# Turning layer-norm tiles a unit later, folding the slot bias into phi, and projecting some keys and values behind the mixture's last block

## What was changed

1. In the first three attentions TensorE turns, and ScalarE keeps, tile k-3 of the mixture's tail where it was k-2; the tail's last step moves a unit on.
2. Keys of groups 2 and 3 and values of group 2 of layers 1 and 2 have buffers of their own and are projected behind the last expert block of the mixture before ("late"), ahead of the tail; they leave the units.
3. The first group's bf16 queries are copied by VectorE, a quarter at a time, instead of by GpSimd in one piece.
4. The slot bias: since a normed row sums to zero, the weights' first feature row is subtracted from all rows of phi (GpSimd, eight pieces, in units 16 to 23 of the third attention), the first row is then overwritten with the bias, and the first feature of the turned tile with ones. The bf16 bias matmul, its parts and their way over memory are gone.

```diff
@@ ln_keep (ScalarE)
+        if s == Soft.s:
+            a.activation(self.xnT[:, 0, b * P:(b + 1) * P], bank[:, 0:P], ACT.Identity, scale=self.not_first,
+                         bias=self.ident[:, 0:1]).then_inc(*self.astep.up())
+            a.activation(self.xnT[:, 1, b * P:(b + 1) * P], bank[:, P:2 * P], ACT.Copy).then_inc(...)
+            return
@@ tail_pe and tail_act of Begin and Moe
-        if lo <= k - 2 < hi:
-            self.c.ln_turn(0, k - 2)
+        if lo <= k - 3 < hi:
+            self.c.ln_turn(0, k - 3)
@@ SmallAttention.order_projections
             self.carried = [x for x in self.projections(1) + self.projections(0) if x[1] != "q"]
+            self.late = [x for x in self.projections(2) + self.projections(3) if x[1] == "k" or x[:2] == (2, "v")]
...
-            todo = [... if (i, kind, m) not in self.carried]
+            todo = [... if (i, kind, m) not in self.carried + self.late]
@@ tail_steps
-        steps = (2, 1, 2, 1) + (1,) * 8
+        steps = (2, 1, 2, 1) + (1,) * 9
@@ dve_project
+        if (g, kind) == (0, "q"):
+            for i in range(4):
+                v.wait_ge(*self.first_copies[g, bi, i])
+                v.tensor_copy(self.qb4[0][:, bi, i, :], self.q4[0][:, bi, i, :]).then_inc(...)
@@ new, with its like for PE, ACT and POOL; Moe calls each at the end of its own engine's steps
+    def late_dve(self):
+        if self.late:
+            self.tail.late_may_begin(self.c.nc.vector, self.late_end)
+        for x in self.late:
+            self.dve_project(x)
+    def late_may_begin(self, engine, end):
+        buffers = -(-(end - self.behind.carry_end) // (BYTES[F32] * self.wide))
+        last = max(i for i in range(self.blocks) if i % self.nw < buffers)
+        engine.wait_ge(*self.downed.at(self.steps.index(("routed", last)) + 1))
@@ Soft.ahead_pool, called behind each unit of the third attention
+        g, n = self.c.nc.gpsimd, u - 16
+        if n in (0, 4):
+            g.wait_ge(*self.phi_loaded.at(2 + n // 4))
+        if 0 <= n < 8:
+            cs = slice(n % 2 * 512, (n % 2 + 1) * 512)
+            part = self.phi[:, n % 4 // 2, n // 4 * SLOTS // 2:(n // 4 + 1) * SLOTS // 2][:, cs]
+            g.tensor_tensor(part, part, self.phi_first[:, cs], ALU.subtract).then_inc(...)
@@ Soft.pe_logits
         for k in range(KD):
-            t.matmul(c.banks[j], ..., self.phi[:, k, cs], start=k == 0, stop=False)
-        t.matmul(c.banks[j], c.onesb[0:3, 0:P], self.phib[:, cs], start=False, stop=True).then_inc(...)
+            mm = t.matmul(c.banks[j], ..., self.phi[:, k, cs], start=k == 0, stop=k == KD - 1)
+        mm.then_inc(*self.logits_made.up())
@@ Soft.sp
+        q.wait_ge(*self.phi_less_first.at(8))
+        q.dma_start(self.phi[0:1, 0, :], c.d["phi_b"]).then_inc(*self.bias_row_loaded.up())
```

More of the change, by code:

```diff
@@ L70, in __init__ @@
         self.sixteens = self.sb("sixteen_of_64", [P, 4])
+        self.not_first = self.sb("all_but_first", [P, 1])
         self.gates = self.sb("gates", [P, 8])
@@ L212, in dve @@
         v.tensor_reduce(c.sixteens, c.ident.rearrange("p (c i r) -> p i c r", c=2, i=4), AX.XY, ALU.add).then_inc(*c.consts.up())
-        v.wait_ge(*c.consts.at(13))
+        v.tensor_scalar(c.not_first, c.ident[:, 0:1], -1.0, 1.0, ALU.mult, ALU.add).then_inc(*c.consts.up())
+        v.wait_ge(*c.consts.at(14))
         v.wait_ge(*c.gates_set.at(1))
@@ L222, in act @@
         a.activation(c.gates, c.gates, ACT.Tanh).then_inc(*c.gates_set.up())
-        a.wait_ge(*c.consts.at(13))
+        a.wait_ge(*c.consts.at(14))
     def load_x(self, b):
@@ L266, in tail_pe @@
     def tail_pe(self, k, lo, hi):
-        if lo <= k - 2 < hi:
-            self.c.ln_turn(0, k - 2)
+        if lo <= k - 3 < hi:
+            self.c.ln_turn(0, k - 3)
     def tail_act(self, k, lo, hi):
-        if lo <= k - 2 < hi:
-            self.c.ln_keep(0, k - 2)
+        if lo <= k - 3 < hi:
+            self.c.ln_keep(0, k - 3)
     def pool_more(self):
@@ L305, in __init__ @@
             self.bq, self.bk, self.bv, self.gbo, self.bq4 = earlier.bq, earlier.bk, earlier.bv, earlier.gbo, earlier.bq4
-            self.ones2, self.kT, self.v2, self.kb = earlier.ones2, earlier.kT, earlier.v2, earlier.kb
+            self.ones2 = earlier.ones2
+            self.kT, self.v2, self.kb = earlier.kT[0:2], earlier.v2[0:2], earlier.kb[0:2]
         else:
@@ L318, in __init__ @@
         self.carry_end = c.at
+        self.kT = self.kT + [t("late_keys_T", [P, KD, self.tok]) for _ in range(2)]
+        self.kb = self.kb + [t("late_keys_bf16", [P, KD, self.tok], BF16) for _ in range(2)]
+        self.v2 = self.v2 + [t("late_values_of_two_heads", [P, self.group, HEADS, 32])]
+        self.late_end = c.at
         if mask:
@@ L329, in __init__ @@
         self.o_col = [t("attn_outT", [P, KD, P]) for _ in range(2)]
-        self.tables = 2 if earlier else 6
+        self.tables = 3 if earlier else 7
         sig = c.named
@@ L337, in __init__ @@
         self.q_kept, self.k_kept, self.v_kept = sig("queries"), sig("keys"), sig("values")
-        self.q_rough = sig("queries_bf16")
+        self.q_first, self.q_rough = sig("first_queries_bf16"), sig("queries_bf16")
+        self.first_copies = {}
         self.scored, self.maxed = sig("scores_for_max"), sig("row_maxima")
@@ L358, in order_projections @@
         if self.layer == 0:
-            self.carried, self.first = [], self.projections(0)
+            self.carried, self.late, self.first = [], [], self.projections(0)
         else:
             self.carried = [x for x in self.projections(1) + self.projections(0) if x[1] != "q"]
+            self.late = [x for x in self.projections(2) + self.projections(3) if x[1] == "k" or x[:2] == (2, "v")]
             self.first = [x for x in self.projections(0) if x[1] == "q"]
@@ L367, in order_projections @@
             slots = later if g else at_first
-            todo = [(slots[kind][m], (i, kind, m)) for i, kind, m in self.projections(g + 1) if (i, kind, m) not in self.carried]
+            todo = [(slots[kind][m], (i, kind, m)) for i, kind, m in self.projections(g + 1) if (i, kind, m) not in self.carried + self.late]
             for slot, x in sorted(todo):
                 self.behind[2 * self.group * g + slot].append(x)
-        order = self.carried + self.first + [x for u in range(units) for x in self.behind[u]]
+        order = self.carried + self.late + self.first + [x for u in range(units) for x in self.behind[u]]
         self.place_of = {x: i for i, x in enumerate(order)}
@@ L418, in pe_scores_for_max @@
         if b % self.group == 0:
-            t.wait_ge(*self.q_rough.at(self.count_of[g, "q", m]))
+            t.wait_ge(*(self.q_rough.at(self.count_of[g, "q", m] - KD) if g else self.q_first.at(m + 1)))
             t.wait_ge(*self.keeper((g, "k", m)))
@@ L430, in pe_scores_for_max @@
                 r = slice(64 * j, 64 * j + 64)
-                mm = t.matmul(c.banks[j][:, i * P:(i + 1) * P], self.qb4[g % 2][r, m, i, ts], self.kb[g % 2][r, m, ts],
+                mm = t.matmul(c.banks[j][:, i * P:(i + 1) * P], self.qb4[g % 2][r, m, i, ts], self.kb[g][r, m, ts],
                               start=not self.mask and i == 0, stop=True, skip_group_check=True)
@@ L448, in pe_scores_for_exp @@
             r = slice(64 * j, 64 * j + 64)
-            mm = t.matmul(c.banks[2 + j].rearrange("p (h q) -> p h q", h=4), self.kT[g % 2][r, m, ts], self.q4[g % 2][r, m, :, ts],
+            mm = t.matmul(c.banks[2 + j].rearrange("p (h q) -> p h q", h=4), self.kT[g][r, m, ts], self.q4[g % 2][r, m, :, ts],
                           start=False, stop=True, skip_group_check=True)
@@ L470, in pe_times_v @@
                     h = 8 * m + 2 * j + ab
-                    w = self.ones2[:, ab, :] if part else self.v2[g % 2][:, bi, h, :]
+                    w = self.ones2[:, ab, :] if part else self.v2[g % 3][:, bi, h, :]
                     mm = t.matmul(c.banks[o][32 * j:32 * j + 32, cols], w, self.probs[u % 2][:, j // 2, 2 * (j % 2) + ab, :],
@@ L485, in pe_out_project, with late_pe @@
         c.freed[i] = c.of_tile(c.ln_var, self.s + 1, b)
+    def late_pe(self):
+        for x in self.late:
+            self.pe_project(x)
     def carry_pe(self, g):
@@ L495, in pe @@
             if x[1:] == ("q", 0):
-                for k in range(self.group + 2):
+                for k in range(self.group + 3):
                     self.tail.tail_pe(k, 0, self.group)
@@ L528, in act_project @@
         a.wait_ge(*self.projected.at(self.place_of[x] + 1))
+        if kind == "k":
+            a.activation(self.kb[g][:, m, :], bank, ACT.Identity, bias=self.bk[:, m:m + 1]).then_inc(*c.astep.up())
+            a.activation(self.kT[g][:, m, :], bank, ACT.Identity, bias=self.bk[:, m:m + 1]).then_inc(*self.k_kept.up())
+            return
         if g >= 2:
             a.wait_ge(*self.shifted.at(2 * (g - 1) * self.group))
[L531 to L534, removed]
         for i in range(4):
@@ L537, in act_project @@
```

(69 more changed lines are left out.)

5 lines of the change are left out of this document (2 added, 3 removed).

## What the kernel has to compute

```
for n in range(4):
    x = x + tanh(g_xattn[n]) * attention_n(layernorm(x), ctx)   # 0: plain, 1: with relative bias and mask, 2: plain, 3: wide heads
    x = x + tanh(g_ffn[n]) * ffn_n(layernorm(x))                # 0: top-1 of 8 experts, 1: top-2 of 8 + shared, 2: soft mixture, 3: product keys

# ffn_2, the soft mixture, per tile of tokens
logits = x @ phi_w.T + phi_b            # 2048 slots = 64 experts x 32
D = softmax(logits over an expert's slots); C = softmax(logits over experts)
X_tilde = D.T @ x;  Y = C @ expert(tanh(norm(X_tilde)))
```

## The kernel as it stood

| | |
|---|---|
| median of three runs | 2356.72 us (2356.42 to 2361.83) |
| the profiled execution | 2353.06 us, span 2351.6 us, granted clock 0.942 |
| busy | PE 2090.6 us (89%), DVE 1243.2 (53%), ACT 736.7 (31%), POOL 508.7 (22%) |
| chain that ended last | PE 78%, DVE 10%, issue 4%, POOL 4%, ACT 3%, DMA 2% |
| turning of normed tiles, L137 PE | 57.8 us busy; idle before 115.7 us, of it 105.9 for x_normed L162 |
| logits and bias in the soft mixture | L1732 128.1 us busy, L1733 24.6 us busy (64 matmuls) |
| scores for the maxima of the first unit, second attention | 2.10 us of waiting for POOL's bf16 queries (L687) |

### Its profile

One profiled execution on the slowest core, in us unless ns is written; L12 is line 12 of the kernel. 1 busy time (PEld: TensorE's weight loads), 2 busy tenths in 40 slices (PEclk: granted clock), 3 DMA queues, 4 the chain that ended last, 5 costly groups with the idle time before them and its releaser, 6 DMA issues.

```text
span 2351.6 us, 39168 instructions
## 1 busy us (share of the span) xinstructions
PE 2090.6 (89%) x15625; PEld 1528.2 (65%) x15625; DVE 1243.2 (53%) x2705; ACT 736.7 (31%) x1465; POOL 508.7 (22%) x737
## 2 busy tenths in 40 slices
PE   6898799867989999985897899988999999998887
PEld 3455688733559999963553355567876777775587
DVE  3565122256784222235566977757743545455587
ACT  3432121133421111123333333412224443332563
POOL 2321200064433200036221332310000000000365
PEclk9998899978998999987899999999999999998889
DMA  2003677410105399931100111394300000000000
GB/s 95 2 2 108 255 292 278 167 34 14 42 10 199 123 324 342 327 121 41 37 2 21 70 72 54 117 331 179 108 19 1 1 1 1 1 20 1 1 17 21
DMA packets 63995, 226.35 MB, mean 96 GB/s; under 512 B 13876, under 2 KB 38980, under 8 KB 48840
## 3 DMA queue, kind: packets, MB, share of 16 engines
q1 hardware_dynamic: 59208, 211.27, 25.1%
q0 software_dynamic: 4608, 12.59, 1.6%
HBM read 182.40 MB, written 41.43 MB: 95 GB/s over the span
## 4 chain that ended last, share of the span: by engine, by line
PE 78%; DVE 10%; issue 4%; POOL 4%; ACT 3%; DMA 2%; SPq 0%; DVEq 0%; POOLq 0%; ACTq 0%
PE bank L1239 14%; PE bank L1253 7%; PE bank L868 5%; PE bank L1785 5%; PE bank L1843 5%; PE bank L449 4%; PE bank L472 4%; PE bank L1732 4%; PE bank L137 3%; PE bank L409 3%; PE bank L926 3%; PE bank L936 3%; PE bank L861 2%; PE bank L445 2%; PE bank L483 2%
## 5 line engine op out<-in xcount | busy, mean ns | idle before, releaser
L1239 PE MATMUL bank<-block_T,expert_w 128*128 128x128 f32 (+1 forms) x2352 | 279.2, 277 | 1.6 <-issue 1.6
L1239 PEld LDWEIGHTS bank<-block_T,expert_w 128*128 128x128 f32 (+1 forms) x2352 | 270.6, 188 | 14.1 <-issue 9.3
L1441 DVE TENSOR_TENSOR hidden<-silu,bank 128x256 f32<-128x256 f32 x202 | 78.5, 389 | 282.3 <-ACT silu L1329 282.3
L154 POOL TENSOR_SCALAR ln_var_eps<-ln_mean_var 128x1 f32<-128x1 f32 x128 | 31.3, 245 | 861.9 <-DVE ln_mean_var L149 861.6
L1329 ACT ACTIVATE silu<-bank 128x256 f32<-128x256 f32 x202 | 72.3, 358 | 402.6 <-PE bank L1239 401.2
L137 PE MATMUL bank<-identity,x_normed 128*128 128x128 f32 x256 | 57.8, 314 | 115.7 <-DVE x_normed L162 105.9
L182 DVE SCALAR_TENSOR_TENSOR x_residual<-bank,gates,x_residual 128x256 f32<-128x256 f32 x80 | 38.7, 484 | 229.5 <-PE bank L483 111.8
L597 DVE TENSOR_REDUCE row_max<-bank 128x4 bf16<-128x512 f32 x192 | 123.1, 683 | 58.8 <-PE bank L431 58.2
L1525 POOL DMA_INDIRECT gathered<-sorted_y,pos_int x48 | 48.7, 1015 | 475.6 <-DMA sorted_y<-block_out 464.0
L1253 PE MATMUL bank<-expert_w,hidden 128*128 128x256 f32 (+1 forms) x588 | 141.6, 383 | 0.0
L137 PEld LDWEIGHTS bank<-identity,x_normed 128*128 128x128 f32 x256 | 32.7, 154 | 152.1 <-issue 107.9
(11 more groups left out here) (280 smaller groups left out, 4120.7 us busy)
## 6 DMA issues: line engine op xcount, KB each, us to landing
expert_w<-in_L_experts SPq DMA_DIRECT2D x39, 1536.0 KB, 9.0
expert_w<-in_L_experts SPq DMA_DIRECT2D x23, 2176.0 KB, 8.7
combine_exp_rows<-slot_logits SPq DMA_DIRECT2D x16, 1024.0 KB, 3.9
expert_w<-in_expert_w SPq DMA_DIRECT2D x11, 1024.0 KB, 8.3
dispatch<-combine_exp_rows SPq DMA_DIRECT2D x10, 1024.0 KB, 4.9
block_rows<-sorted_x SPq DMA_DIRECT2D x62, 128.0 KB, 8.5
sorted_y<-block_out SPq DMA_DIRECT2D x62, 128.0 KB, 8.8
slot_logits<-combine_exp_rows SPq DMA_DIRECT2D x6, 1024.0 KB, 4.8
```

The lines of the kernel that those rows point to most:

```text
L1239: mm = t.matmul(c.banks[o][0:m, at:at + P], w[:, col:col + m], x_in[:, k, :], start=k == 0, stop=k == KD - 1)
L1441: v.tensor_tensor(self.hid[s % 2][0:m, gr[0]:gr[0] + len(gr), :], self.silu[number % 2][0:m, 0:size].rearrange("p (c t) -> p c t", t=P), c ...
```

## Measured

The kernel now needs 2.6% less time.

The changed kernel took 2297.68 us (median of four runs, 2291.76 to 2301.61) against 2356.57 us before: a ratio of 0.9743, 95% interval 0.9718 to 0.9768. That is 59 us less by the medians and 61 us less by the ratio, which goes by all runs. The profiled execution of the changed kernel took 2291.76 us (span 2290.5 us, granted clock 0.948) and that of the kernel before 2353.06 us, so the two traces differ by 61 us.

The account below looks back on a forecast made before the run. TensorE, 78% of the chain of waits, was taken as the bound, limited differently by stage. Terms -19 - 30 - 12 + 8 - 4 + 3 = -54 us, cut to 46 us for overlap, gave 2311 us, range 2288 to 2340.

Parts of the forecast that it names:

- The later turns: First three attentions: scores run beside VectorE's tail work, 1 us for each of 36 units, about 30 us gained.
- The soft mixture: Slot logits without the bias matmul: tile falls to about 14.9 us, twelve tiles give 19 us, first four almost nothing.
- The moved projections: Keys and values moved into the wait before the first turn: 6 us for each of two layers, 12 us gained.
- The price at the third attention's start: VectorE serves four values before the gathered rows: first turn about 6 us later, second attention 2 us, 8 us paid.
- The first bf16 queries on VectorE: First group's query copies in three layers: 1.5 us given back in each, 4 us gained.
- The 8 us taken off because gains overlap in the same units: Whole sum: gains overlap in the same units, so 46 us is taken off the time instead of 54 us.
- The subtractions in phi on GpSimd: Slot weights phi, on GpSimd: cost of perhaps 3 us.
- The path named as the strongest to slower: Soft tiles stay 16.5 us, VectorE's chain holds attention units, late third attention keeps clock 0.7: near 2366 us; slower 0.04.

## Afterwards

### Why the prediction was right, and where its sizes were off

The main cause of the measured outcome is that TensorE turns each normed tile a unit later. With that alone, on the kernel before, the kernel took 2310.17 us, 48 of the 61 us by the ratios; with that alone put back in the changed kernel it took 2341.28 us, 41 us of the gain lost. Before, the turn stood ahead of the unit's scores in TensorE's fixed order and waited for VectorE to add, measure and norm a tile in the same unit; VectorE in turn needed the scores for its maxima. TensorE's wait for normed tiles over the three attentions fell from 98.4 us to 15.2 us, while 23.5 us of a new wait for a free PSUM bank came ahead of the turns, and the first 14 units of the three attentions from 84.9, 110.6 and 103.4 us to 74.8, 86.5 and 78.4 us.

The forecast was 2311 us, from 2288 to 2340 us; 2297.68 us lies inside, 13 us below the middle. That it lies so near is in part luck: the turns gave 11 to 18 us more than their term, and the soft mixture, the moved projections and the copies together about as much less. Term by term:

- The later turns, forecast at 30 us from 1 us in each of 36 units, less in the first attention: right in mechanism, mis-sized, and the term with the largest miss. They gave 41 to 48 us. Where it took 1 us a unit, the first units of the second and third attention became 1.9 us shorter each (24.1 and 25.0 us over 13 intervals, other parts of the change included), and the first attention, which was to have less to give, gave 10.1 us. With the turn in its old unit but behind the first scores the kernel took 2315.2 us: half of the gain is that the first scores no longer stand behind the turn, half that the rest of the unit's work does not either.
- The soft mixture, forecast at 19 us: too large. The two traces differ there by 13.7 us. With the bias matmul alone put back the kernel took 2305.58 us, 6 to 8 us more, and its trace is 11.7 us longer in this stretch. A tile from the fifth on was forecast at 14.9 us and takes 15.25 us where it took 16.5 us. The sum took only TensorE's work off, and that was right (14.81 us of work are left); it had no term for the 0.44 us a tile that TensorE now waits for VectorE's maxima. The first four tiles were forecast to give almost nothing and cost 1.8 us together.
- The moved projections, forecast at 12 us gained and 8 us paid: the net of 4 us measured nearly nothing. With them alone put back the kernel took 2299.96 us, 1 us more by the ratios. The price at the third attention's start was right (6.3 us for a forecast of 6), and the gain behind it was 5.9 us. The second attention's later units, where the rest of the gain was to come from, took 5.7 us more than before the change, at a granted clock of 0.89 and not 1.00; with the projections alone put back it was 2.5 us more, at 0.97.
- The first bf16 queries on VectorE, forecast at 4 us: wrong. With them on GpSimd again the kernel took 2296.62 us, no slower. The term priced only TensorE's wait for the copy. That went to 0.8 us in the third attention (from 4.5 us with the copies on GpSimd), but VectorE stood 6.03 us waiting for the queries with the tail's rows unserved, and TensorE then waited 6.7 us for the first maxima.
- The 8 us taken off because gains overlap in the same units: not shown either way. The turns alone gave 48 us on the kernel before; the other three parts without the turns gave 20 us (2341.28 us, 0.9916 of before); that is 68 us, and all four together gave 61 us by the ratio 0.9743. The difference of 7 us is less than the 10 us that the three intervals leave open. By the single profiled executions the turns alone gave 43 us, the other three parts 12 us and all four 61 us, which shows no overlap at all.
- The subtractions in phi on GpSimd, forecast to cost 3 us: not measured by themselves; they are in the 6 to 8 us of the bias.

The path named as the strongest to slower did not come: a soft tile fell to 15.25 us, the attention units were held by the turn, and the third attention's first 14 units ran at a clock of 0.87 where it was 0.76. A lower clock came instead in the second attention, as the last section shows.

### What to carry to other kernels

In a fixed order on each engine, look for an instruction that waits for a result of the same step and stands ahead of work that another engine needs in that step. Here a step later took away 57 of the 116 us that TensorE stood ahead of such instructions, and 48 us of the time. Moved only behind the first such work in its own step it gave half as much. Look also at the buffer that it then holds or needs: 23.5 us of the waiting that is left is for a free bank. Work moved into a gap is free only for engines that have a gap there: the moved projections filled TensorE's wait but were served by VectorE, which had rows to take up, and in the third attention the start came as much later as the units became shorter (6.3 and 5.9 us). A copy moved to an engine that is in the chain brings its own wait into that engine's order; count that wait and not only the copy.

### What the runs showed of the hardware that was not expected

A lower granted clock in a later stretch took back a part of the gain. In units 14 to 31 of the second attention the kernel with nothing but the later turns has the same work as the kernel before; windows of each, before first:

```profile
602.50:698.20 95.70, 82.78 (x1014) 48.77 (x1012) 78.11 (x136) 32.42 (x55) 39.93 (x92) 1.00 0.05 12
```

```profile
572.20:674.00 101.80, 88.86 (x1014) 51.29 (x1012) 78.13 (x136) 32.42 (x55) 39.93 (x92) 0.93 0.05 11
```

VectorE, ScalarE and GpSimd are busy the same time to 0.02 us, while TensorE's 1014 records take 88.86 us and not 82.78 us, at a mean granted clock of 0.93 and not 1.00. The stretch is 6.1 us longer, which is just TensorE's difference. The granted clock of the traces is always one of two levels, full and half (2.4 and 1.2 GHz), and 0.93 means that a part of the stretch ran at the lower one. The first units of the same attention, at 0.81 before (479.0 to 596.7 us), ran at 0.89 with the later turns (474.0 to 566.4 us).

It would be easy to put this down to the later turns, but the changed kernel with its turns put back shows it as well, with the first units as slow as 0.82:

```profile
601.60:703.20 101.60, 88.44 (x1012) 50.73 (x1011) 76.82 (x132) 29.89 (x51) 39.62 (x91) 0.89 0.05 13
```

Of the eight kernels' traces only that of the kernel before has 1.00 in these units. The two others without the moved projections have 0.93 and 0.97, the five with them 0.88 to 0.91. So the lower clock goes more with the moved projections than with the turns. Why it falls there is open. The Trainium skill, "TensorE: Matmul & The Clock Gate", Part 1, gives these two levels for an idle and a busy array and says that the clock goes by how busy the array has been recently. This case agrees on the levels. That the same work in the same order gets a different clock does not contradict it, and no run here shows what tipped it.

A GpSimd instruction held up one of VectorE. In the soft mixture VectorE's product for the dispatch weights takes 1.23 us, and 4.27 us when GpSimd works on the logits; it does so in the kernel before too (4.27 us at 1281.24). The timeline of the changed kernel, around the first tiles:

```profile
1232.83 4.51 POOL L2073 TENSOR_TENSOR slot_logits<-slot_logits,slot_max 128x2048 f32<-128x2048 f32 x1 [16.10 <-DVE slot_max L1960]
...
1234.14 4.27 DVE L1972 TENSOR_TENSOR dispatch<-dispatch,expert_sum 128x1024 f32<-128x1024 f32 x1
...
1239.07 0.61 PE L1775 MATMUL bank<-expert_max,minus_identity 128*128 128x512 bf16 x1 [4.49 <-DVE expert_max L1953]
1239.46 3.62 PE L1768 MATMUL bank<-phiT,x_normed_T 128*128 128x512 f32 x4
```

GpSimd ends at 1237.34 and VectorE 1.07 us later, about the time it needs alone. The Trainium skill, "SBUF — State Buffer", section "SBUF: two separate sides", says that a VectorE instruction with two inputs in SBUF and a GpSimd instruction that reads SBUF share a port pair, which one of them holds for its whole length while the other blocks; this trace agrees. TensorE has done its logits sooner than before and so stands 4.49 us for the maxima behind that product, where it stood 3.12 us before. Its next four records then take 3.62 us, where they took 1.88 us at the same place before: half speed, the lower level of the clock. The mean clock of the first four tiles is 0.83; before it was 0.94 over the same tiles. By the chain of waits the slot maxima of the first and second tile were 14.56 us apart before (1276.10 to 1290.66) and are 15.46 us apart after (1228.98 to 1244.44). From the first tile's maxima to the fifth's it is 58.9 to 59.0 us in the three kernels with the bias matmul and 60.7 to 61.1 us in the five without. So in the tiles that VectorE bounds, taking work off TensorE made the tile longer, by half a microsecond each. That the lower clock is the way it does so is read from the one tile above and was not tested by itself.
